# Focal attention layer: one schedule over all heads with longer distances between its stages, and unused bf16 matmuls in two of every four steps

**Profiler page.** How to read it: one execution, slowest core, us unless ns; L and a number is a source line. 1 busy time by engine, 2 the same in 40 slices (tenths; PEclk the granted TensorE clock), 3 DMA queues, 4 the chain that set the end, 5 groups by cost and what they waited for, 6 DMA issues and landing times. The chain is left out here.

```text
span 1414.2 us, 21991 instructions
## 1 busy us (share of the span) xinstructions
PE 1119.9 (79%) x6014; PEld 761.2 (54%) x6015; DVE 734.8 (52%) x2363; ACT 684.1 (48%) x1978; POOL 482.8 (34%) x622
## 2 busy tenths in 40 slices
PE   5648992699999999339983687839999999996784
PEld 2526771455555554327762555625666666664563
DVE  5682226546666653662226773255555555565622
ACT  4323441357777775114432433326666766661431
POOL 0007762111111111027750046623333333333573
PEclk9668996559999999559995869959999999996897
DMA  4401113000000000401112021120000000002113
GB/s 135 157 1 47 50 43 110 0 1 1 1 0 0 0 1 0 157 15 49 48 46 61 33 102 39 47 97 1 1 2 1 1 1 1 1 1 105 45 51 84
DMA packets 42375, 54.40 MB, mean 38 GB/s; under 512 B 7072, under 2 KB 36224, under 8 KB 41136
## 3 DMA queue, kind: packets, MB, share of 16 engines
q1 hardware_dynamic: 34096, 36.54, 7.7%
q0 software_dynamic: 8192, 16.79, 4.6%
HBM read 39.65 MB, written 13.66 MB: 38 GB/s over the span
## 5 line engine op out<-in xcount | busy, mean ns | idle before, releaser
L914 DVE TENSOR_TENSOR moe_hidden<-bank,moe_silu 128x352 f32<-128x352 f32 (+1 forms) x128 | 62.4, 487 | 251.4 <-ACT moe_silu L780 251.4
L1646 POOL TENSOR_SCALAR rel_prob<-rel_prob,rel_rz 128x256 f32<-128x256 f32 x256 | 119.2, 478 | 208.0 <-DVE rel_rz L1792 207.9
L715 PE MATMUL bank<-moe_wu,moe_xgT 128*128 x512 | 176.0, 468 | 1.0 <-DVE moe_hidden L914 0.9
L615 POOL DMA_INDIRECT moe_xg<-moe_tokens,moe_source x128 | 125.5, 981 | 150.1 <-DVE moe_source L897 112.3
L1753 ACT ACTIVATE rel_prob<-rel_prob,rel_nmax 128x256 f32<-128x256 f32 x256 | 127.1, 499 | 86.3 <-DVE rel_nmax L1785 86.3
L621 POOL DMA_INDIRECT moe_results<-moe_y,moe_target x128 | 125.7, 982 | 73.3 <-DVE moe_y L920 55.6
L1296 PE MATMUL bank<-foc_prob,foc_v 128*32 128x256 f32 x512 | 138.0, 397 | 1.7 <-ACT foc_prob L1369 1.7
L1450 DVE TENSOR_REDUCE foc_nmax<-bank 128x2 f32<-128x512 f32 x128 | 88.5, 691 | 92.7 <-PE bank L1265 88.2
L248 PE MATMUL bank<-identity,stream_n 128*128 128x128 f32 x128 | 34.5, 430 | 127.5 <-DVE stream_n L207 73.8
L1376 ACT ACTIVATE foc_junk<-bank,foc_nmax 128x256 f32<-128x256 f32 x256 | 118.3, 470 | 34.3 <-DVE foc_nmax L1450 33.8
L1785 DVE CUSTOM_DVE_ANT_0 rel_prob<-bank,rel_bias 128x256 f32<-128x256 f32 x256 | 93.3, 421 | 57.3 <-PE bank L1697 57.3
(11 more groups left out here) (304 smaller groups left out, 2295.1 us busy)
## 6 DMA issues: line engine op xcount, KB each, us to landing
moe_back<-moe_results SPq DMA_DIRECT2D x24, 256.0 KB, 4.2
moe_wu<-in_ffn_up SPq DMA_DIRECT2D x2, 2816.0 KB, 10.2
moe_wu<-in_ffn_up SPq DMA_DIRECT2D x2, 2048.0 KB, 8.3
rel_flip<-rel_table SPq DMA_DIRECT2D x1, 3072.0 KB, 10.3
moe_wd<-in_ffn_down SPq DMA_DIRECT2D x2, 1536.0 KB, 14.5
moe_tokens<-stream_n SPq DMA_DIRECT2D x8, 256.0 KB, 8.4
moe_xg<-moe_tokens,moe_source POOLq DMA_INDIRECT x128, 2.6
moe_results<-moe_y,moe_target POOLq DMA_INDIRECT x128, 2.3
```

The lines of the kernel that those rows point to most:

```text
L615: pool.indirect_dma_start(xg[k % UNROLL][:, :], None, tokens.ap(), bass.IndirectOffsetOnAxis(ap=source[:, k:k + 1], axis=0)).then_inc(gath ...
L715: ins = pe.matmul(c.bank[2 * half + t % 2][:, 0:F], xgT[t % 2][:, :], w, start=True, stop=True)
L1646: ins = pool.tensor_scalar(part, part, rz[:, k % PRING, j, t:t + 1], 1.0, ALU.mult, ALU.mult)
```

**Timings so far.**

- median of 3 runs: 1423.74 us (1423.37 to 1426.7)
- profiled execution: 1416.0 us, its span 1414.2 us
- TensorE, VectorE, ScalarE, GpSimd busy: 79%, 52%, 48%, 34% of the span
- mean granted TensorE clock: 0.870 of full speed
- first score matmul of the focal layer: at 263.0 us of the span
- its last output matmuls: begin at 569.14 us, take 1.20 us
- L1296, weighing: 512 matmul instructions, 138.0 us busy
- L1265 and L1283, scores: 256 each, 69.4 and 52.6 us busy
- L1376, sums of exponentials: 256 activations 118.3 us, 256 accumulator reads 51.9 us
- L1369, exponentials: 128 activations, 87.9 us busy
- L1450, maxima: 128, 88.5 us busy

**Reference program.**

```python
x = x + focal(_layernorm(x), ...)

def focal(x, Wqkv, bqkv, Wproj, bproj, alpha, gamma):
    q, k, v = ...                      # (8, 16 heads, 256, 8)
    attn = einsum('bhqd,bhkd->bhqk', q, k) * SCALE
    attn = softmax(attn)
    attn = power(attn, gamma) * alpha
    attn = attn / (attn.sum(-1) + 1e-06)
    out = einsum('bhqk,bhkd->bhqd', attn, v)
    return out.reshape(b, n, c) @ Wproj.T + bproj
```

**Modification.** The hardware loop and its counters go, and every engine runs one unrolled list of steps over all 128 heads. The second scores of a head come 9 steps after its first (16 before); both are issued in turn, one matmul of each. The four heads of a block are weighed together, 6 steps or more after their second scores, with the heads in the inner loop; for that the exponentials have 8 buffers (2 before). The first scores have three banks (2), the sums one bank (2). The value projection reads the normalised input itself, without GpSimd's copy. From the time of the second scores on, two of every four steps begin with four bf16 matmuls of 512 columns into the sums' bank, whose result nothing reads.

```diff
-    LOOPS = (B - 4) // 2
+    HEADS_ALL = B * HEADS
+    LAG = 9
+    STEPS = range(-14, HEADS_ALL + 36)
...
+        spare = c.sb("foc_spare", [P, CH], BF16)
...
-        prob = [c.sb(f"foc_prob{i}", [P, TPB, N]) for i in range(2)]
+        prob = [c.sb(f"foc_prob{i}", [P, TPB, N]) for i in range(2 * HPB)]
...
-        s1_bank, s2_bank = (lambda h: c.bank[h % 2]), (lambda h: c.bank[2 + h % 2])
-        o_bank, proj_bank = (lambda blk: c.bank[4 + blk % 2]), c.bank[6]
+        s1_bank, s2_bank = (lambda g: c.bank[(0, 1, 5)[g % 3]]), (lambda g: c.bank[2 + g % 2])
+        o_bank, proj_bank = c.bank[4], c.bank[6]
...
+        projections = lambda step: at(step, -14, HEADS, B)
+        spreads = lambda step: at(step, -7, HPB, BLOCKS)
+        value_projections = lambda step: at(step, 6, HEADS, B)
+        nmax_turns = lambda step: at(step, 6, HPB, BLOCKS)
+        sums = lambda step: at(step, 15, HPB, BLOCKS)
+        o_turns = lambda step: at(step, 20, HPB, BLOCKS)
+        out_turns = lambda step: at(step, 37, HEADS, B)
+        outputs = lambda step: at(step, 41, HEADS, B)
...
+            def scores(g1, g2):
+
+                work = []
+                if 0 <= g1 < HEADS_ALL:
...
+                    if g1 >= 3:
+                        pe.wait_ge(e1_done, g1 - 2)
...
+                if 0 <= g2 < HEADS_ALL:
...
+                    if g2 >= 2:
+                        pe.wait_ge(prob_ready, g2 - 1)
...
                 for t in range(TPB):
-                    ins = pe.matmul(s1_bank(h)[:, t * N:(t + 1) * N], q1[n % 2][r:r + ROWS, blk, t * P:(t + 1) * P],
-                                    k1[n % 2][r:r + ROWS, blk, :], start=True, stop=True)
-                ins.then_inc(s1_done, 1)
+                    for bank, still, moving, blk, r, done in work:
+                        ins = pe.matmul(bank[:, t * N:(t + 1) * N], still[r:r + ROWS, blk, t * P:(t + 1) * P],
+                                        moving[r:r + ROWS, blk, :], start=True, stop=True)
+                        if t == TPB - 1:
+                            ins.then_inc(done, 1)
...
-            def weigh(n, it, h):
+            def weigh(m):
...
+                if m >= 1:
+                    pe.wait_ge(oT_ready, m)
+                pe.wait_ge(prob_ready, (m + 1) * HPB)
                 for t in range(TPB):
-                    ins = pe.matmul(o_bank(blk)[r:r + ROWS, 0:N], v[n % 2][:, t, h, :], prob[h % 2][:, t, :],
-                                    start=(t == 0), stop=(t == TPB - 1))
+                    for h in range(blk * HPB, (blk + 1) * HPB):
+                        r = (h % HPB) * ROWS
+                        ins = pe.matmul(o_bank[r:r + ROWS, 0:N], v[n % 2][:, t, h, :], prob[h % (2 * HPB)][:, t, :],
+                                        start=(t == 0), stop=(t == TPB - 1))
+                ins.then_inc(av_done, 1)
...
+            def keep_busy(m):
+
+                if m >= 0:
+                    pe.wait_ge(oT_ready, m + 1)
+                for _ in range(4):
+                    pe.matmul(o_bank[:, :], spare[:, 0:P], spare[:, :], start=True, stop=True)
+
+            for step in STEPS:
+                if 0 <= step - LAG < HEADS_ALL and step % HPB in (2, 3):
+                    keep_busy((step - 18) // HPB)
+                scores(step, step - LAG)
+                for kind, when in ((weigh, sums), (turn_nmax, nmax_turns), (turn_o, o_turns), (turn_out, out_turns),
+                                   (output, outputs), (project, projections), (project_v, value_projections),
+                                   (spread, spreads)):
+                    for i in when(step):
+                        kind(i)
```

More of the change, by code:

```diff
@@ L1118, in _ @@
                                   ALU.add).then_inc(y_added, 1)
[L1123 to L1134, removed]
 def focal_layer(core):
@@ L1158, in focal_layer @@
     SCALE = HD ** -0.5
-    LOOPS = (B - 4) // 2
+    BLOCKS = B * NBLK
+    HEADS_ALL = B * HEADS
+    LAG = 9
+    STEPS = range(-14, HEADS_ALL + 36)
     with c.ctx:
@@ L1192, in focal_layer @@
+        (loaded, cleared, xbo_done, proj_done, proj_free, raw_ready, high_done,
+         low_done, placed_f, spread_done, qk_ready, v_done, v_ready, s1_done, max_done, e1_done,
+         zpow_ready, d_step, nmax_ready, nmax_turned, q2_ready, s2_done, prob_ready, av_done,
+         oT_ready, o_turned, turn_free, out_ready, out_turned, outT_ready, y_done, y_added, spare_made) = (
             c.sem("foc_" + n) for n in names)
         block = c.ctx.enter_context(nc.Block())
-        s1_bank, s2_bank = (lambda h: c.bank[h % 2]), (lambda h: c.bank[2 + h % 2])
@@ L1198, in focal_layer, with at @@
-        o_bank, proj_bank = (lambda blk: c.bank[4 + blk % 2]), c.bank[6]
+        s1_bank, s2_bank = (lambda g: c.bank[(0, 1, 5)[g % 3]]), (lambda g: c.bank[2 + g % 2])
+        o_bank, proj_bank = c.bank[4], c.bank[6]
         left, right = c.bank[7][:, 0:N], c.bank[7][:, N:2 * N]
         LOADS = 12
[L1202 to L1215, removed]
+        def at(step, first, every, count):
+            i = (step - first) // every
+            return range(i, i + 1) if (step - first) % every == 0 and 0 <= i < count else ()
@@ L1230, in _, with take_bank, project, spread @@
             pe.wait_ge(placed_f, 1)
[L1231 to L1236, removed]
+            pe.wait_ge(spare_made, 1)
+            uses = {"proj": 0, "turn": 0}
+            def take_bank(name, free):
+                if uses[name]:
+                    pe.wait_ge(free, uses[name])
+                uses[name] += 1
+            def project(n):
+                take_bank("proj", proj_free)
+                x = c.xnT[:, n * N:(n + 1) * N]
                 pe.matmul(proj_bank[:, 0:N], wq[:, :], x, start=True, stop=True)
                 pe.matmul(proj_bank[:, N:2 * N], wk[:, :], x, start=True, stop=True).then_inc(proj_done, 1)
-            def spread(n, it, i):
+            def spread(m):
+                n, i = m // NBLK, m % NBLK
                 if i == 0:
-                    pe.wait_ge(low_done, nth(it, n, 1, 0))
-                pe.wait_ge(proj_free, proj_uses.next(it))
+                    pe.wait_ge(low_done, n + 1)
+                take_bank("proj", proj_free)
                 for which in range(2):
@@ L1249, in spread, with project_v @@
                 ins.then_inc(spread_done, 1)
-            def project_v(n, it):
-                pe.wait_ge(proj_free, proj_uses.next(it))
-                pe.wait_ge(xb_ready, nth(it, n, 1, 0))
+            def project_v(n):
+                take_bank("proj", proj_free)
                 for t in range(TPB):
-                    ins = pe.matmul(proj_bank[:, t * HEADS * VC:(t + 1) * HEADS * VC], xb[:, t * P:(t + 1) * P],
-                                    wv[:, :], start=True, stop=True)
+                    ins = pe.matmul(proj_bank[:, t * HEADS * VC:(t + 1) * HEADS * VC],
+                                    c.xnT[:, n * N + t * P:n * N + (t + 1) * P], wv[:, :], start=True, stop=True)
@@ L1269, in turn_nmax @@
-            def turn_nmax(n, it, blk):
-                pe.wait_ge(nmax_ready, nth(it, n, NBLK, blk))
+            def scores(g1, g2):
+                work = []
+                if 0 <= g1 < HEADS_ALL:
+                    if g1 % HPB == 0:
+                        pe.wait_ge(qk_ready, g1 // HPB + 1)
+                    if g1 >= 3:
+                        pe.wait_ge(e1_done, g1 - 2)
+                    n, blk, r = g1 // HEADS, g1 % HEADS // HPB, (g1 % HPB) * ROWS
+                    work.append((s1_bank(g1), q1[n % 2], k1[n % 2], blk, r, s1_done))
+                if 0 <= g2 < HEADS_ALL:
+                    if g2 % HPB == 0:
+                        pe.wait_ge(q2_ready, g2 // HPB + 1)
+                    if g2 >= 2:
+                        pe.wait_ge(prob_ready, g2 - 1)
+                    n, blk, r = g2 // HEADS, g2 % HEADS // HPB, (g2 % HPB) * ROWS
+                    work.append((s2_bank(g2), k1[n % 2], q2, blk, r, s2_done))
+                for t in range(TPB):
+                    for bank, still, moving, blk, r, done in work:
[3 more added lines that the diff above has]
+                            ins.then_inc(done, 1)
@@ L1272, in turn_nmax @@
+            def turn_nmax(m):
+                pe.wait_ge(nmax_ready, m + 1)
+                take_bank("turn", turn_free)
                 for t in range(TPB):
                     ins = pe.transpose(left[:, t * P:(t + 1) * P],
-                                       nmax_wide[:, t, blk, :, :].rearrange("p h r -> p (h r)"), c.ident[:, :])
+                                       nmax_wide[:, t, m % NBLK, :, :].rearrange("p h r -> p (h r)"), c.ident[:, :])
                 ins.then_inc(nmax_turned, 1)
[L1277 to L1281, removed]
-                for t in range(TPB):
-                    ins = pe.matmul(s2_bank(h)[:, t * N:(t + 1) * N], k1[n % 2][r:r + ROWS, blk, t * P:(t + 1) * P],
-                                    q2[r:r + ROWS, blk, :], start=True, stop=True)
```

(203 more changed lines are left out.)

79 lines of the change are left out of this document (6 added, 73 removed).

**Predicted.** The prediction took TensorE's order of work to bound the focal layer, then ScalarE: 202 + 18 + 12 + 12 us make 244, 63 less; 8 given back for waits leaves 55 less, 1369 us, between 1348 and 1402.

**Outcome.** New time over old: 1.0064, so slower.

The changed kernel takes 1429.47 us (median of 16 runs, 1425.53 to 1432.68), against 1423.52 us for the kernel before, run beside it 16 times (1408.49 to 1430.95). The ratio is 1.0064, 95% interval 1.0036 to 1.0091: slower by 0.6%. The forecast was 1369 us, between 1348 and 1402.

A forecast was written before the change was run, and what follows sets the result against it.

The forecast's parts named there:

- The change takes TensorE off the path: Focal layer: TensorE's order of work stops being the limit; weighing four heads in turn costs at most 2.2 us a block.
- The real work of a step: Focal layer, TensorE: estimated at 1.1 to 1.3 us a step, with unused matmuls adding about 0.4.
- ScalarE then sets the pace, 1.70 us a step: Focal layer: ScalarE bounds the steps; 119 steps with both kinds of scores at 1.70 us make 202 us.
- the terms for start, end and the steps at half clock: Focal layer: one-kind steps at both ends add 18 us, start and tail 12, some ten half-clock steps 12.
- 8 us for waits that the single and shared banks leave: Focal layer: 8 us of the 63 us gain given back for waits on the single sums bank and shared banks.
- The unused matmuls fill TensorE and the clock stays: Focal layer: unused matmuls fill TensorE to nearly the whole step, so a fall to 1.2 GHz is held unlikely.
- The strongest way to the other side: Focal layer mostly at 1.2 GHz: 2.8 us a step, layer about 380 us, kernel about 1495; slower overall had chance 0.09.

**Why the prediction was wrong.**

**The main cause.** TensorE stood still until VectorE had emptied a bank, and the scores for VectorE and ScalarE stood behind it in its queue. In each step VectorE first took the maximum of the step's new scores, and only then emptied the banks that TensorE had filled a step earlier. The kernel before had that order too, and TensorE waited only 4.4 us between 320 and 540 us of the span; but there the bank of turns and outputs was used six times in a sequence of 16 heads, once in two steps that follow each other, and in the new schedule it is used ten times, four times in such a pair. Here TensorE waited 54.8 us in that stretch, about 10.2 us in every sequence, 41.2 us of it at those four pairs. With the emptying put ahead of the maximum, and nothing else altered, the kernel takes 1342.02 us, 0.9435 of the kernel before (0.9354 to 0.9516), where the change as made gives 1.0064 (1.0036 to 1.0091). A sequence falls from 41.0 to 28.1 us, and TensorE's waits from 10.2 to some 1.9 us. The shared bank counts too: with the outputs in a bank of their own, taken from the first scores, the kernel took 1395.98 us, 0.9802.

**"The change takes TensorE off the path": half right.** The weighing shrank more than forecast: four heads are weighed in 1.07 us, 0.27 us a head where 0.55 was allowed. The real work of a step is about as forecast (1.1 to 1.3 us): with the emptying first TensorE was busy 148.94 of 160 us at steps of 1.76 us, and less 0.52 us for two groups of unused matmuls in four steps that leaves about 1.1 us, an estimate. But an engine is off the path only if nothing waits for it, and the forecast looked at its work, not at its stops. Between 320 and 540 us ScalarE and VectorE waited 61.9 and 84.7 us for scores that TensorE had not issued.

**"ScalarE then sets the pace, 1.70 us a step": the step that failed.** The steps took 2.56 us. ScalarE set the pace in a part of each sequence only: it was busy 2.00 of 2 us at 402, and not at all from 420 to 422. With the emptying first a step took 1.76 us, so the pace was well judged for a schedule almost without stops. That kernel even took less than forecast: its layer lasted 236.4 us, where the sum, with its 8 us for waits, came to 252, so the terms for start, end and the steps at half clock (42 us together) were too large; no run measures them one by one.

**"8 us for waits that the single and shared banks leave": the term that was mis-sized.** Waits of 54.8 us stand in 220 us of the layer alone. The forecast compared VectorE's mean load, 1.4 us a step, with ScalarE's 1.64, and did not walk through the order in which VectorE frees a bank and TensorE asks for it. The schedule itself showed this: an output turn one step behind a turn of sums in one bank, and a maximum ahead of the emptying.

The Trainium skill, TensorEngine Tiling (Array Packing), section "PSUM Bottleneck", says that tiling speeds up TensorE but not the emptying of its banks, which may become the bottleneck. The trace agrees that the emptying became the limit, but not by its amount: VectorE was busy 124.67 of 220 us, less than before (140.57), and emptied the banks too late.

**"The unused matmuls fill TensorE and the clock stays": wrong.** The granted clock from 320 to 540 us was 0.88, where the kernel before had 1.00, and TensorE was busy 165.26 us, where it had been 215.48. The clock fell to half as the stops ended: one of 3.52 us ended at 458.98, and the stretch from 459 to 462 us ran at 1.2 GHz. A group of four unused matmuls takes 1.04 us at 2.4 GHz and 1.93 us at 1.2 GHz, and it stood in front of the scores. All 256 took 84.0 us, 0.66 us a step, where the forecast had 0.4. The Trainium skill, TensorE: Matmul & The Clock Gate, section "A second HAM failure mode: psum-queue depth-cycling", describes a kernel in which short idle times between groups of matmuls, as banks are cycled, make the clock swing between its two levels. This trace agrees as to the swing: 1.00 at 457 to 458 us, 0.50 from 459 to 462 and 1.00 again from 463 to 464. The stops are not the whole account of the clock: without unused matmuls and with the outputs in a bank of their own, TensorE was busy 200.44 of 220 us and the clock was 0.52.

**What the unused matmuls are worth.** Without them the clock was 0.51 for the whole stretch, and yet the kernel took 1422.0 us, ratio 1.0021 (0.9979 to 1.0063), no slower than with them (1.0064, 1.0036 to 1.0091). With eight in a group it took 1482.73 us. With four, but behind the scores of their step, it took 1383.9 us, 0.9725, and TensorE's waits fell from about 10.2 to 5.2 us a sequence. In the change as made they neither won nor lost: what they gave in clock they took in time, and their place in front of the scores cost about 3.4% of the kernel.

**The strongest way to the other side** was given as a clock at 1.2 GHz for most of the layer and a kernel of 1495 us. The kernel did end slower, but by another way. And even with the clock at half for the whole layer, without unused matmuls, it was 1422.0 us, 2.50 us a step with the stops in it, and 2.26 us a step with the outputs in a bank of their own as well. The forecast had put down 2.8 us a step, unused matmuls included.

What stays open is how the 12.9 us that a sequence gains with the emptying first divide between the waits themselves (about 8.3 us, by the lists of waits) and the clock and the unused matmuls behind them. They come together, and no run holds the clock fixed. Nor was a schedule run that keeps VectorE's order and sets the uses of each bank further apart.

**What to carry to other kernels.**

When a pipeline gets longer distances and shared banks, write down for each bank who frees it and behind which instruction that stands in the freeing engine's order. Mean loads hide a hand-over of two in-order engines, and emptying a bank before taking up new work can be worth more than any of the larger edits. Matmuls that only hold the clock are best tried where the engine would wait anyway, behind what others wait for (1383.9 us here) and not in front of it (1429.47 us); before adding them, measure the kernel at the lower clock without them.

**What the runs showed of the hardware that was not expected.**

TensorE's busy share did not tell its clock. With the outputs in their own bank and without unused matmuls, TensorE shows 200.44 us busy of 220 at a granted clock of 0.52; with the unused matmuls 183.22 us busy of 220 at 0.94. The kernel before had 215.48 us busy at 1.00, with the heads weighed one behind the other. In the two runs without unused matmuls the real work of the new schedule, packed in columns and rows, had a mean clock of 0.51 and 0.52 over the 220 us.

Sixteen instructions of four heads in four column groups take 1.07 us, one head's four instructions 1.05 us, so the columns are shared almost for nothing; at 1.2 GHz, in the kernel without unused matmuls, the same sixteen took 1.93 us.
